# Attention with a feed-forward layer on one core: the product with V taken for two steps at a time

## The edit

`probs` holds four steps instead of two. `weigh` is no longer called once in each step: steps 2, 4, ... 14 call it twice, for the two steps before, and step 0 of the next group calls it for steps 14 and 15. The wait for the saved accumulator moves from steps 1 and 9 to steps 2 and 10. ScalarE's wait ahead of a step's exponentials is for the product of the step four earlier. `gate` and `o_sb` are now names for the memory of `x_sb` and `y_sb`.

```diff
+    TOGETHER = 2
+    PROB_STEPS = 2 * TOGETHER
...
-        probs = sb("probs", [P, 2, GH, HALF], F32)
+        probs = sb("probs", [P, PROB_STEPS, GH, HALF], F32)
...
-        gate = sb("gate", [P, B * NT, C], F32)
-        o_sb = sb("o_sb", [P, B * NT, C], F32)
+        gate = x_sb
+        o_sb = y_sb
...
-                                          v_aug[:, j % BUF, tile, h, :], probs[:, s % 2, h, :],
+                                          v_aug[:, j % BUF, tile, h, :], probs[:, s % PROB_STEPS, h, :],
...
-                    if s % HS == 1 and not (first and s == 1):
+                    if s % HS == TOGETHER and not (first and s == TOGETHER):
 
                         pe.wait_ge(acc_saved, 2 * n + s // HS)
-                    if s > 0:
-                        weigh(n, s - 1, j, last)
-                    elif not first:
-                        weigh(n - 1, STEPS - 1, j - 1)
+                    if s > 0 and s % TOGETHER == 0:
+                        for before in range(s - TOGETHER, s):
+                            weigh(n, before, j, last)
+                    elif s == 0 and not first:
+                        for before in range(STEPS - TOGETHER, STEPS):
+                            weigh(n - 1, before, j - 1)
...
-            weigh(NG - 1, STEPS - 1, (NG - 1) % BUF, last=True)
+            for before in range(STEPS - TOGETHER, STEPS):
+                weigh(NG - 1, before, (NG - 1) % BUF, last=True)
...
-                    if not (first and s < 2):
-
-                        act.wait_ge(pv_done, STEPS * n + s - 1)
+                    if not (first and s < PROB_STEPS):
+
+                        act.wait_ge(pv_done, STEPS * n + s - PROB_STEPS + 1)
...
-                        nc.scalar.activation(probs[:, s % 2, h, :], ring_ps[:, slot(fill_rank(0, u, last)), :], ACT.Exp,
+                        nc.scalar.activation(probs[:, s % PROB_STEPS, h, :], ring_ps[:, slot(fill_rank(0, u, last)), :], ACT.Exp,
```

## What the kernel has to compute

```python
x = inputs.reshape(B, T, 16, 8).transpose(0, 2, 1, 3)
q = x * rotation_params[None, :, None, :]
k = x * entangle_params[None, :, None, :]
v = x
attn_scores = einsum('bhid,bhjd->bhij', q, k) * scale
out = einsum('bhij,bhjd->bhid', softmax(attn_scores), v)
...
x = layernorm(x + attention(x))
x_prev = x shifted by one token
xr = mu_r * x + (1 - mu_r) * x_prev
xk = mu_k * x + (1 - mu_k) * x_prev
x = layernorm(x + sigmoid(xr @ W_r.T) * (square(relu(xk @ W_k.T)) @ W_v.T))
```

## Baseline

| | |
|---|---|
| time, median of three runs | 447.07 us (446.13 to 449.62) |
| span of the profiled execution | 447.4 us |
| TensorE busy | 406.0 us, 91% |
| VectorE busy | 356.7 us, 80% |
| ScalarE busy | 298.5 us, 67% |
| GpSimd busy | 50.6 us, 11% |
| share of the chain that ended last: TensorE | 83% |
| of it: products with V / scores / maxima units | 27% / 25% / 25% |
| share of the chain: VectorE | 7% |

### Its profile

One profiled execution on the slowest core, in us unless ns is written; L12 is line 12 of the kernel. 1 busy time (PEld: TensorE's weight loads), 2 busy tenths in 40 slices (PEclk: granted clock), 3 DMA queues, 4 the chain that ended last, 5 costly groups with the idle time before them and its releaser, 6 DMA issues.

```text
span 447.4 us, 7379 instructions
## 1 busy us (share of the span) xinstructions
PE 406.0 (91%) x2197; PEld 130.3 (29%) x2237; DVE 356.7 (80%) x420; ACT 298.5 (67%) x584; POOL 50.6 (11%) x106
## 2 busy tenths in 40 slices
PE   4088999999999999999969999999999999999854
PEld 3011222222222232322212222222222232445423
DVE  5399888888888888888856888888888888797766
ACT  5400577777777777777747777777777777666671
POOL 9900010001000100000000100010001000012321
PEclk9999999999999999999998999999999999999986
DMA  5536300021002100110012000300000000000020
GB/s 147 149 91 216 98 11 3 0 72 37 3 0 67 42 2 1 54 55 1 1 48 66 1 2 3 105 3 0 3 0 3 1 1 2 0 3 1 1 70 25
DMA packets 10997, 15.57 MB, mean 35 GB/s; under 512 B 2448, under 2 KB 8464, under 8 KB 10384
## 3 DMA queue, kind: packets, MB, share of 16 engines
q1 hardware_dynamic: 10960, 15.08, 11.4%
HBM read 10.68 MB, written 4.19 MB: 33 GB/s over the span
## 4 chain that ended last, share of the span: by engine, by line
PE 83%; DVE 7%; issue 3%; DMA 2%; ACT 2%; SPq 2%; POOL 0%; POOLq 0%; ACTq 0%; DVEq 0%
PE ring_ps L432 27%; PE ring_ps L421 25%; PE max_ps L403 25%; DVE neg_max L789 2%; PE max_ps L451 1%; ACT probs L718 1%; DMA q_stack<-q_parts 1%; DMA columns<-in_L_ffn_mu_k_dram 1%; PE max_ps L475 1%; PE max_ps L483 1%; PE ring_ps L411 1%; DMA q_stack<-max_turned 1%; SPq L281 0%; PE ring_ps L475 0%; DVE qk_parts L876 0%
## 5 line engine op out<-in xcount | busy, mean ns | idle before, releaser
L789 DVE TENSOR_REDUCE neg_max<-max_ps 128x1 f32<-128x1024 f32 x256 | 301.6, 1219 | 69.2 <-PE max_ps L403 69.2
L718 ACT ACTIVATE probs<-ring_ps 128x512 f32<-128x512 f32 x512 | 267.9, 604 | 89.1 <-PE ring_ps L421 79.7
L403 PE MATMUL max_ps<-k_stack,q_stack 125*128 125x512 bf16 x512 | 163.6, 403 | 15.5 <-DMA q_stack<-q_parts 11.9
L421 PE MATMUL ring_ps<-q_stack,k_stack 128*128 128x512 bf16 x472 | 148.1, 384 | 6.9 <-issue 4.8
L432 PE MATMUL ring_ps<-probs,v_aug 128*32 128x512 f32 x1024 | 137.0, 607 | 0.1
L421 PEld LDWEIGHTS ring_ps<-q_stack,k_stack 128*128 128x128 bf16 x512 | 40.3, 97 | 149.9 <-ACT probs L718 124.9
L403 PEld LDWEIGHTS max_ps<-k_stack,q_stack 125*128 125x128 bf16 x512 | 49.1, 100 | 71.4 <-DVE neg_max L789 21.1
L1013 POOL TENSOR_TENSOR max_parts<-neg_max,no_max 128x16 bf16<-128x16 f32 x16 | 3.5, 220 | 345.1 <-DVE neg_max L789 345.1
L432 PEld LDWEIGHTS ring_ps<-probs,v_aug 128*32 128x32 f32 x1024 | 20.2, 108 | 52.5 <-ACT probs L718 45.2
L664 ACT ACTIVATE max_turned<-ring_ps 48x128 bf16<-48x128 bf16 x16 | 4.3, 270 | 37.2 <-PE ring_ps L411 37.2
L1055 POOL TENSOR_TENSOR rstd<-var_eps,minus_half 128x4 f32<-128x4 f32 (+1 forms) x10 | 9.0, 899 | 37.3 <-DVE var_eps L846 37.3
(11 more groups left out here) (72 smaller groups left out, 123.5 us busy)
## 6 DMA issues: line engine op xcount, KB each, us to landing
k_stack<-k_parts SPq DMA_DIRECT2D x24, 192.0 KB
q_stack<-q_parts SPq DMA_DIRECT2D x48, 96.0 KB
q_parts<-qk_parts SPq DMA_DIRECT2D x10, 128.0 KB, 3.4
k_parts<-qk_parts SPq DMA_DIRECT2D x5, 256.0 KB, 3.2
x_sb<-in_L_attn_inputs_dram SPq DMA_DIRECT2D x4, 256.0 KB, 3.6
out_dram<-o_sb SPq DMA_DIRECT2D x3, 256.0 KB, 2.2
q_stack<-max_turned SPq DMA_DIRECT2D x16, 12.0 KB
out_dram<-o_sb SPq DMA_DIRECT2D x2, 128.0 KB, 1.8
```

What stands on the lines that cost most here:

```text
L403: mm = nc.tensor.matmul(max_ps[:, e % 2, half, :], q_stack[0:MAX_ROW, buf, tile // HS2, h, tile % HS2 * P:(tile % HS2 + 1) * P], k_stack[0 ...
L421: nc.tensor.matmul(ring_ps[:, slot(fill_rank(0, u, last)), :], k_stack[:, j % BUF, h, tile * P:(tile + 1) * P], q_stack[:, j % BUF, half, ...
L718: nc.scalar.activation(probs[:, s % 2, h, :], ring_ps[:, slot(fill_rank(0, u, last)), :], ACT.Exp, scale=SCALE).then_inc(ring_drained, 1)
L789: nc.vector.tensor_reduce(neg_max[:, tile // (NT // 2), column:column + 1], max_ps[:, e % 2, :, :].rearrange("p k t -> p (k t)"), AX.X, AL ...
```

## Timing with the edit

The kernel now needs 3.8% more time.

The change makes the kernel slower: 464.98 us (464.06 to 465.58, four runs) against 448.35 us (446.13 to 449.62, four runs), a ratio of 1.0377 with a 95% interval of 1.0327 to 1.0428. The profiled executions span 462.2 and 447.4 us.

A forecast was written before the change was run, and what follows sets the result against it. The prediction took TensorE to bound the steady stage at 2.84 us a step. Waiting for VectorE behind paired products would add 0.23 to 0.38 us over about 59 pairs, 14 to 22 us: 462 us, range 456 to 468.

The forecast's parts named there:

- What bounds the steady stage: Steady stage before the change: TensorE never idle, 2.84 us a step; VectorE needs only 2.36 us and idles 0.48 us.
- The wait behind a pair of products: Fourth maxima unit after two products needs the second one reduced: 5.91 to 6.06 us for two steps, against 5.68.
- don't set the pair: ScalarE's four exponentials take about 2.1 us per step, no limit, except perhaps 0.1 us where the transposed maximum takes a slot.
- The sum: Added time over about 59 pairs of steps: 0.23 to 0.38 us each, 14 to 22 us, leaning to the lower end.
- The tail: End of the last group: the last product pair adds up to 0.85 us behind the last exponential.
- The way it could have been faster: If TensorE meets no wait and second products take 0.85 us: 0.15 us off per pair, 63 times, 438 us.
- The shared memory and the longer buffer: The shared memory of the two pairs of tiles costs nothing, as their old contents are dead by then.

## Looking back

### Why the kernel became slower, and what the prediction had of it

**The main cause.** With two products in a row TensorE gives VectorE and ScalarE nothing new for 1.86 us, longer than the buffers between them reach, and has to wait for both behind it. Maxima go through two buffers, scores through a ring of three. In a plain pair of steps, one in which ScalarE has nothing but its eight exponentials, the fourth maxima unit waits for the reduction of the second: 5.88 us for two steps in place of 5.67. With VectorE's reductions halved this fell to 5.65 us and the kernel to 455.6 us; with ScalarE's exponentials halved instead it stayed at 5.88 us, and the kernel took 458.1 us. With both halved a pair took 5.43 us, TensorE's own work, and the kernel 433.6 us, 6.7 us less than the kernel with single products and the same two reliefs (440.4 us, single runs). With the products apart again and all else of the change kept the time was 448.8 us, ratio 1.001 to the kernel before. Two steps without a copy or a save took 5.67 us with single products, whether or not VectorE and ScalarE had half their work. So pairing saves TensorE 0.24 us in two steps and makes it wait 0.45 us in a plain pair (5.88 - 5.43), 0.55 us in one with the transposed maximum (6.03 - 5.48), 0.71 us in one in which ScalarE saves the accumulator (6.14 - 5.43). Over a group of eight pairs the products give 1.9 us back and the waits cost 4.3 us.

**What bounds the steady stage.** The prediction had TensorE at 2.84 us a step with no idle time before the change, and VectorE with 0.48 us to spare. That held: halving the work of both other engines left two steps of the kernel before at 5.67 us.

**The wait behind a pair of products.** The prediction followed a chain from the end of one pair of products to the end of the next: to the first maxima unit, to its reduction, two reductions and the release of TensorE, to the products, and the products themselves, 5.91 to 6.06 us in all. The trace has 0.44 + 0.64 + 2.41 + 0.53 + 1.86 = 5.88 us: the same chain, each link within 0.05 us of the predicted one, and the products, forecast at 1.85 to 2.00 us, at the lower end.

**ScalarE.** Here a step failed. The prediction said that ScalarE's exponentials, 2.1 us a step, "don't set the pair", except perhaps by 0.1 us where the transposed maximum takes a slot. It compared ScalarE's work with the step, not its chain from the end of the products on. That chain, the wait for the first tile, five exponentials, and what is left of TensorE's two steps, is 5.65 us, as measured with VectorE's reductions halved, and lies 0.23 us below VectorE's. With the copy of the transposed maximum, 0.27 us, in it, the pair takes 6.03 us, 0.15 us over a plain one where it was 0.05 us before (5.72 against 5.67): the 0.1 us that was guessed. The save of the accumulator, 0.59 us, which the prediction didn't name at all, gives 6.14 us, 0.26 us over a plain pair twice a group. With ScalarE's exponentials halved both come down to 5.88 us; with VectorE's reductions halved both stay, at 6.02 and 6.14 us.

**The sum.** It was 0.23 to 0.38 us on each of 59 pairs, 14 to 22 us, taken at the lower end. The plain pairs cost less than its lower bound, 0.21 us where 0.23 stood, the pairs with saves more, 0.47 us; the mean is 0.30 us a pair. That the mean lies inside the bounds is in part luck: the save, left out of the sum, makes up for what the plain pairs fall short. 59 times 0.30 us would be 18 us, and the two profiled executions differ by 14.8 us: the products of the first group's step 2 start at 53.6 us where that step's product started at 55.6, 1.0 us of it because a product less lies ahead of them, and the last group lost only 0.4 us between the products in its step 2 and those in its step 14. The forecast of 462 us stands against 464.98 us, inside the range of 456 to 468 us. Of the 3 us between them 1.3 us is that the kernel before itself has a median of 448.35 us over four runs where the forecast started from 447.

**The tail.** The prediction put up to 0.85 us on the last pair behind the last exponential. From the start of the last product, now of the last pair, to the end were 19.7 us before (from 427.76) and are 20.6 us (from 441.63), 0.9 us more. Of this 0.85 us lies ahead of the next matmul, which starts 2.73 us behind the pair where it started 1.88 us behind the single product.

**The way it could have been faster.** The prediction had 0.15 us a pair, 438 us, if no wait came up. The condition failed, and the size was too small too: the real saving is 0.24 us. The step between full-width matmuls and products in 32 columns costs on both sides: 0.10 us on the way in (0.53 us from a unit to the product, 0.43 from a unit to the next score), and 0.14 us in the products (two single ones take 2.00 us, a pair 1.86 us, its second starting 0.88 us behind its first). The Trainium skill, TensorEngine Tiling (Array Packing), Key Properties, has it that changing the tiling mode, not just the tile, drains TensorE. The traces fit that, with 0.24 us for one change there and back, but do not show it by itself: at the same places the matmuls change between bfloat16 and float32, and no run separated the two.

**The shared memory and the longer buffer.** They cost nothing, as forecast: 448.8 us with both and single products.

**Order of work doesn't repair it.** With the first maxima unit behind a pair made after one score tile instead of two the plain pair became 5.81 us and the time stayed at 465.6 us: VectorE's chain got shorter and ScalarE's longer, and the two chains lie only 0.23 us apart. More buffers might help, but the program's PSUM tiles take four banks for the ring and the accumulator and four for the maxima. The Trainium skill, Trainium Kernel Development and Optimization, NeuronCore Architecture, gives 8 banks, so these are all. The Trainium skill, Trainium Kernel Development and Optimization, Best Practices, says that "consistent bubbles can mean SBUF/PSUM ran out". The changed kernel has such a repeated gap, TensorE's 0.45 us in every plain pair, but no run gave it more banks or split them otherwise, so that they would close it is not shown.

### What to carry to other kernels

Before two pieces of work of one engine are put together, ask what the engines that it feeds do in the meantime: a stretch longer than the buffers reach came back here as a wait behind it, on every round. Follow that chain for each consumer from the end of the stretch, with its latency and its number of buffers, and with the small extra jobs that it has in some rounds; comparing busy time per round misses it. An engine with a fifth of its time free can still become the limit.

### What the runs showed of the hardware beyond that

In every one of the eight kernels TensorE stands still once in the middle, with "issue" as the releaser, at the step where the program's loop over three groups turns round: 3.51 us before the change, 3.07 us after it, 3.21 us in the paired kernel with both reliefs (VectorE's reductions and ScalarE's exponentials halved), 1.83 us in the unpaired kernel with the same reliefs, and 2.58 to 3.58 us in the others. Windows of that place (busy us and count of each engine, granted clock, DMA share, GB/s), one of the kernel before:

```profile
229.00:236.00 7.00, 3.49 (x18) 0.99 (x17) 2.77 (x3) 2.49 (x6) 0.00 (x0) 0.93 0.34 102
```

one of the changed kernel:

```profile
238.00:244.00 6.00, 3.61 (x16) 1.14 (x20) 3.06 (x3) 2.07 (x4) 0.00 (x0) 0.79 0.41 119
```

and four of the paired kernel with both reliefs:

```profile
218.00:220.00 2.00, 1.88 (x12) 0.67 (x8) 0.77 (x2) 1.32 (x4) 0.00 (x0) 1.00 0.00 0
220.00:225.00 5.00, 1.90 (x8) 0.74 (x8) 1.30 (x2) 1.27 (x4) 0.00 (x0) 0.94 0.36 102
225.00:230.00 5.00, 5.00 (x26) 1.29 (x24) 1.20 (x2) 1.20 (x5) 0.00 (x0) 0.72 0.46 142
230.00:236.00 6.00, 6.00 (x36) 2.16 (x35) 3.17 (x6) 3.18 (x10) 0.00 (x0) 1.00 0.02 5
```

A mean of 0.72 over five microseconds is a stretch at 1.2 GHz and one at 2.4 GHz; the pair of products in it took 3.04 us (225.38 to 228.42) instead of 1.86. In seven of the eight traces the granted clock is 0.50 over some microseconds behind the stop, for instance over 235:238 before the change and 241.5:244.5 after it. The exception is the unpaired kernel with both reliefs, whose stop is the short one of 1.83 us: there it stays at 1.00.

So the group with this turn took 48.64 us in the paired kernel with both reliefs and 47.44 us in the unpaired one with the same reliefs, though the other steady groups were 1.9 us shorter with pairs. In the paired one the clock was also at 0.50 over 381.5:384.5, in the last group, behind a wait of TensorE of 1.55 us; from the products in its step 2 to those in its step 14 that group took 44.6 us there and 42.9 us in the unpaired kernel. Behind a similar wait of 1.61 us in the changed kernel, up to 413.0, it did not fall. These two places are a large part of why the two spans differ by only 6.6 us, where 0.24 us a pair over some 60 pairs would be 14 us; the rest lies ahead of the groups (1.0 us) and at the end (0.9 us). What decides whether the clock falls behind a stop was not tested.
